# Two passes over the edges in place of one, and node stages whose engines overlap, in a four-layer graph network

### What is the reference?

```python
h = jnp.maximum(_layernorm(x, axis=-1), 0.0)
x = x + _L0_gnn_ref(h, edge_index, edge_weight, edge_weight_n2, ...)  # Wh = h @ W + b; sums by src
h = jnp.maximum(_layernorm(x, axis=-1), 0.0)
x = x + _L1_gnn_ref(h, edge_index, edge_attr_64, ...)   # agg = mean of edge_attr_64 by dst, then
                                                        # relu(.@W0+b0), relu(.@W1+b1), .@W2+b2
h = jnp.maximum(_layernorm(x, axis=-1), 0.0)
x = x + _L2_gnn_ref(h, src, dst, ...)                   # maximum by src, two batch norms over edges
h = jnp.maximum(_layernorm(x, axis=-1), 0.0)
x = x + _L3_gnn_ref(h, edge_index, edge_weight, edge_attr_16, ...)  # sums of 128 by src, perceptron
```

### What does the change do?

The sort and aggregation become two stages. `count_and_aggregate` makes the histogram and, beside it, the sums by destination of the first 269 of 403 units; `place_edges` places all 403 and sums the last 134, one for three placed. A tile now takes edge r of each of the 128 partitions' own stretches of 1611, so the numbers are loaded as they lie and nothing is turned. In the look-up the histogram's matmul now comes ahead of the look-up's. The nodes' part of layer 0 runs at the start, while the tables are zeroed. The record unpacking runs beside layer 0's row scatter. The partial tables and the breaks are made beside layer 0's fetch. A projection's rows are scattered batch by batch as they come, and layer 3's two projections are one of 256 columns. The perceptron holds two buffers of all and lets successive batches overlap.

```diff
+            act.wait_ge(step, 2)
+            for source, place in zip((c.src, c.dst, c.edge_weight, c.edge_weight_n2), c.raw_i + c.raw_w):
+                act.dma_start(place[:, 0:ROWS], source[0:P * ROWS].rearrange("(p r) -> p r", p=P))\
+                   .then_inc(c.edges_in, 16)
+                act.dma_start(place[0:LASTP, ROWS:CT], source[P * ROWS:E].rearrange("(p r) -> p r", r=1))\
+                   .then_inc(c.edges_in, 16)
+            act.wait_ge(step, 4)
             for t in range(TABLES):
-                sp.dma_start(c.agg_parts[t].rearrange("(p r) d -> p (r d)", p=P), zeros[:, :]).then_inc(filled, 16)
-            sp.dma_start(c.same[0:EP, :].rearrange("(p r) o -> p (r o)", p=P), units[:, :]).then_inc(filled, 16)
-            sp.wait_ge(filled, 16 * (TABLES + 1))
-            sp.wait_ge(x_in, 32)
+                act.dma_start(c.agg_parts[t].rearrange("(p r) d -> p (r d)", p=P), c.zeros[:, :])\
+                   .then_inc(c.tables_zero, 16)
+            act.dma_start(c.same[0:EP, :].rearrange("(p r) o -> p (r o)", p=P), c.units[:, :])\
+               .then_inc(c.tables_zero, 16)
+            act.dma_start(c.records[SU * UE:EP, :].rearrange("(p r) d -> p (r d)", p=P), c.zeros[:, 0:T * RW])\
+               .then_inc(c.tables_zero, 16)
...
+def rows_of_unit(table, u, full=T):
+
+    return table[0:P * ROWS, :].rearrange("(p r) d -> p r d", p=P)[:, bass.ds(u * T, full), :]
...
+def count_and_aggregate(c, KF, KB, start):
...
+            def spread_dst(g):
+                pe.wait_ge(S["staged"], g.n + 1)
+                if g.late(2):
+                    pe.wait_ge(S["same_made"], g.n - 1)
+                for k in range(T):
+                    for f in range(2):
+                        mm = t.matmul(dst_row[g.s % 2][:, k * P:(k + 1) * P], kb[g.s % 2][:, f, k:k + 1].to_broadcast([P, P]),
+                                      c.identb[:, :], start=(f == 0), stop=(f == 1))
+                mm.then_inc(S["dst_up"], 1)
+
+            def sum_up(g):
+                pe.wait_ge(S["same_made"], g.n + 1)
+                pe.wait_ge(S[f"attr_in{g.s}"], 16 * (g.q + 1) + (16 if last_unit(g) else 0))
+                if g.late(2):
+                    pe.wait_ge(S["sums_copied"], g.n - 1)
+                for k in range(T):
+                    mm = t.matmul(total[g.s % 2][:, k * (D + 1):(k + 1) * (D + 1)], same[g.s % 2][:, k, :],
+                                  attr[g.s][:, k, :], start=True, stop=True)
+                mm.then_inc(S["summed"], 1)
+
+            def count(m):
+                pe.wait_ge(S["hots_made"], m.n + 1)
+                for k in range(T):
+                    mm = t.matmul(h, hot_hi[m.s % 3][:, k, :], hot_lo[m.s % 3][:, k, :], start=False, stop=True,
+                                  skip_group_check=True)
+                mm.then_inc(S["counted"], 1)
+
+            def body(i):
+                for s in range(4):
+                    spread_dst(At(i, s, 4) + 1)
+                    sum_up(At(i, s, 4))
+                    count(At(i, s, 6))
+                for s in range(4, 6):
+                    count(At(i, s, 6))
+
+            spread_dst(at(0, 4))
+            body(0)
+            with pe.Fori(1, AQ) as i:
+                body(i)
+            sum_up(at(AU - 1, 4))
+            count(at(SU - 1, 6))
+            t.matmul(h, zb[:, 0:HI], zb[:, 0:LO], start=False, stop=True, skip_group_check=True)\
+                .then_inc(S["totals"], 1)
...
+            def unit(g):
+                st = Steps(dve, S["step"], PER * g.n)
+                dst = KF[:, 2, tiles(unit_of(g))]
+                dve.wait_ge(S["dst_up"], g.n + 1)
+                if g.late(2):
+                    dve.wait_ge(S["summed"], g.n - 1)
+                v.tensor_tensor(same[g.s % 2][:, :, :], dst_row[g.s % 2][:, :].rearrange("p (k e) -> p k e", k=T),
+                                spread(dst, P), ALU.is_equal).then_inc(S["same_made"], 1)
+                dve.wait_ge(S["same_made"], g.n + 1)
+                for k in range(T):
+
+                    last = v.tensor_tensor_reduce(junk[:, k, :], same[g.s % 2][:, k, :], c.below[:, :], 1.0, 0.0, ALU.mult,
+                                                  ALU.add, dup[:, k:k + 1])
+                last.then_inc(S["dup_made"], 1)
+                st.run(v.tensor_tensor(t0[:, :], c.spare_row[:, :], dst, ALU.subtract))
+                dve.wait_ge(S["dup_made"], g.n + 1)
+                st.run(v.scalar_tensor_tensor(t0[:, :], dup[:, :], 0.0, t0[:, :], ALU.is_gt, ALU.mult))
+                if g.late(4):
+                    landed(dve, g, 4)
+                v.tensor_tensor(row[g.s][:, :], t0[:, :], dst, ALU.add).then_inc(S["row_made"], 1)
+                assert st.n == PER
+
+            def hots(m):
+                if m.late(3):
+                    dve.wait_ge(S["counted"], m.n - 2)
+                v.tensor_tensor(hot_hi[m.s % 3][:, :, :], spread(KB[:, 0, tiles(m.n)], HI),
+                                spread_mid(c.count_hi[:, :], T), ALU.is_equal)
+                v.tensor_tensor(hot_lo[m.s % 3][:, :, :], spread(KB[:, 1, tiles(m.n)], LO),
+                                spread_mid(c.count_lo[:, :], T), ALU.is_equal).then_inc(S["hots_made"], 1)
+
+            def body(i):
+                for s in range(4):
+                    unit(At(i, s, 4))
+                    hots(At(i, s, 6))
+                for s in range(4, 6):
+                    hots(At(i, s, 6))
+
+            body(0)
+            with dve.Fori(1, AQ) as i:
+                body(i)
+            unit(at(AU - 1, 4))
+            hots(at(SU - 1, 6))
+
+            st = Steps(dve, S["step"], PER * AU)
...
+        @block.gpsimd
+        def _(pool):
+            def unit(g):
+                pool.wait_ge(S["sums_copied"], g.n + 1)
+                pool.wait_ge(S["row_made"], g.n + 1)
+                if g.late(2):
+                    landed(pool, g, 2)
+                waited(pool, S["pool_waited"])
+                for k in range(T):
+                    n = T * (g.s % 2) + k
+                    nc.gpsimd.indirect_dma_start(
+                        c.agg_parts[n], bass.IndirectOffsetOnAxis(row[g.s][:, k:k + 1], 0), sums[g.s][:, k, :],
+                        None, compute_op=ALU.add).then_inc(tables_out[n], 16)
+
+            pool.wait_ge(c.tables_zero, 16 * (TABLES + 2))
+
+            def body(i):
+                for s in range(4):
+                    unit(At(i, s, 4))
+
+            body(0)
+            with pool.Fori(1, AQ) as i:
+                body(i)
+            unit(at(AU - 1, 4))
+            for n in range(TABLES):
...
+def place_edges(c, KF, KB, start):
...
+            def tables(r):
+                for k in range(T):
+
+                    act.wait_ge(S["added"], T * r.n + k + 2)
+                    if k or r.late(1):
+                        act.wait_ge(S["picked"], T * r.n + k)
+                    a.copy(table[(k + 1) % 2][:, :], hist[0:HI, 0:LO]).then_inc(S["hist_copied"], 1)
+
...
+            def look_up(r):
+                pe.wait_ge(S["pick_made"], r.n + 1)
+                if r.late(1):
+                    pe.wait_ge(S["picks_read"], r.n)
+                for k in range(T):
+
+                    pe.wait_ge(S["hist_copied"], T * r.n + k + 1)
+                    t.matmul(h, hot_hi[r.s][:, k, :], hot_lo[r.s][:, k, :], start=False, stop=True,
+                             skip_group_check=True).then_inc(S["added"], 1)
+                    t.matmul(picks[:, k * LO:(k + 1) * LO], pick[r.s][:, k * P:(k + 1) * P],
+                             table[k % 2][:, :], start=True, stop=True).then_inc(S["picked"], 1)
+
...
+            def body(i):
+                for s in range(3):
+                    r = At(i, s, 3)
+                    spread_rows(r + 1)
+                    if s == 0:
+                        spread_dst(i)
+                    look_up(r)
+                    if s == 2:
+                        sum_up(i)
...
+            def body(i):
+                for s in range(3):
+                    r = At(i, s, 3)
+                    ready(r + 1)
+                    settle(r)
+                    if s == 1:
+                        unit(i)
...
+            def send(r):
+                pool.wait_ge(S["place_made"], r.n + 1)
+                pool.wait_ge(S["rec_filled"], r.n + 1)
+                pool.wait_ge(S[f"rec_in{r.s}"], 16 * (r.q + 1) + (16 if isinstance(r.q, int) and r.n == SU - 1 else 0))
+                waited(pool, S["pool_waited"])
+                for k in range(T):
+                    nc.gpsimd.indirect_dma_start(
+                        c.records, bass.IndirectOffsetOnAxis(place[r.s][:, k:k + 1], 0), rec[r.s][:, k, :],
+                        None).then_inc(S[f"rec_out{r.s}"], 16)
...
+            def add(i):
+                pool.wait_ge(S["sums_copied"], i + 1)
+                pool.wait_ge(S["row_made"], i + 1)
+                if used(i):
                     for k in range(T):
-
-                        if used(i):
```

(160 more changed lines are left out.)

1004 lines of the change are left out of this document (535 added, 469 removed).

### What did one profiled run look like?

The page is one execution under the profiler, slowest core; times in us unless marked ns, Lnnn a source line. Parts: engine busy times, 40 slices in busy tenths (PEclk is TensorE's granted clock), DMA queues, the critical chain, the costliest instruction groups (busy, mean ns, idle before and its releaser), DMA issues. The chain is left out here.

```text
span 13844.6 us, 171907 instructions
## 1 busy us (share of the span) xinstructions
PE 7380.7 (53%) x38142; PEld 6048.6 (44%) x38142; DVE 6270.3 (45%) x18525; ACT 2390.4 (17%) x6618; POOL 9308.3 (67%) x8457
## 2 busy tenths in 40 slices
PE   3655555555555555336666644111112728888886
PEld 2444444444444444236666642111111425555553
DVE  5744444444444444225555542222223835555552
ACT  0011111111111111001111110000000614444442
POOL 0288888888888888457777751777775027777774
PEclk9999999999999999955565655555555959999996
DMA  1133333333333333243333321333333916666663
GB/s 57 22 58 57 59 57 59 57 59 57 58 58 57 59 57 59 32 108 99 99 100 99 101 65 61 93 92 91 93 92 104 314 51 174 177 181 174 179 177 81
DMA packets 1540429, 1290.96 MB, mean 93 GB/s; under 512 B 922639, under 2 KB 1117156, under 8 KB 1537966
## 3 DMA queue, kind: packets, MB, share of 16 engines
q1 hardware_dynamic: 943742, 728.42, 18.9%
q0 software_dynamic: 451200, 297.17, 15.7%
q10 hardware_dynamic: 145440, 264.83, 5.2%
HBM read 762.72 MB, written 526.79 MB: 93 GB/s over the span
## 5 line engine op out<-in xcount | busy, mean ns | idle before, releaser
L655 POOL DMA_INDIRECT agg_part<-sums,row x1616 | 2533.4, 1568 | 1078.3 <-ACT rec L502 586.5
L547 PE MATMUL picks<-hist_now,pick 104*128 104x64 f32 x3232 | 1091.5, 441 | 1994.0 <-ACT hist_now L507 1953.1
L1933 POOL DMA_INDIRECT l_q<-node_wide,l_idx x1616 | 1682.8, 1041 | 548.8 <-issue 459.7
L1003 POOL DMA_INDIRECT l_q<-normed_rows,l_idx x1616 | 1641.4, 1016 | 575.8 <-issue 492.1
L658 POOL DMA_INDIRECT records<-rec,place x1616 | 1577.7, 976 | 492.6 <-issue 492.6
L1484 POOL DMA_INDIRECT l_q<-node_rows,l_idx x1616 | 1524.7, 943 | 508.9 <-issue 492.2
L547 PEld LDWEIGHTS picks<-hist_now,pick 104*128 104x128 f32 x3232 | 829.4, 317 | 2180.9 <-ACT hist_now L507 2161.8
L1505 PE MATMUL l_qt<-ident,l_q 128*128 128x128 f32 x808 | 225.4, 435 | 1622.3 <-DMA l_q<-node_rows,l_idx 1622.3
L614 DVE CUSTOM_DVE_ANT_0 junk<-picks,shot_lo 128x64 f32<-128x64 f32 x1616 | 265.8, 221 | 1563.6 <-PE picks L547 1563.6
L1551 DVE TENSOR_TENSOR_SCAN l_a<-l_marks,l_a,l_vt 128x512 f32<-128x512 bf16 x202 | 258.5, 1280 | 1446.8 <-PE l_qt L1505 1446.8
L1505 PEld LDWEIGHTS l_qt<-ident,l_q 128*128 128x128 f32 x808 | 144.7, 217 | 1703.1 <-DMA l_q<-node_rows,l_idx 1703.1
(11 more groups left out here) (345 smaller groups left out, 17753.0 us busy)
## 6 DMA issues: line engine op xcount, KB each, us to landing
src_wide<-row_zeros SPq DMA_DIRECT2D x404, 256.0 KB
l_vr<-src_rows SPq DMA_DIRECT2D x404, 256.0 KB, 3.3
l_vr<-src_wide SPq DMA_DIRECT2D x404, 256.0 KB
seg_wide<-l_ob ACTq DMA_DIRECT2D x404, 256.0 KB
src_rows<-row_zeros SPq DMA_DIRECT2D x404, 128.0 KB
l_marks<-same_as_before SPq DMA_DIRECT2D x404, 128.0 KB, 3.1
seg_rows<-l_ob ACTq DMA_DIRECT2D x202, 256.0 KB, 2.1
u_dram<-l_u ACTq DMA_DIRECT2D x202, 256.0 KB, 2.8
```

The costliest lines, as they stand in the source:

```text
L547: t.matmul(picks[:, k * LO:(k + 1) * LO], pick[s][:, k * P:(k + 1) * P], table[k % 2][:, :], start=True, stop=True).then_inc(S["picked"], 1)
L655: nc.gpsimd.indirect_dma_start(c.agg_parts[n], bass.IndirectOffsetOnAxis(row[s][:, k:k + 1], 0), sums[s][:, k, :], None, compute_op=ALU.ad ...
L1003: nc.gpsimd.indirect_dma_start(q[g.s][:, k, h * (D + 1):(h + 1) * (D + 1)], None, c.normed_rows[h], bass.IndirectOffsetOnAxis(idx[g.s // 2 ...
L1933: nc.gpsimd.indirect_dma_start(q[g.s][:, k, :], None, c.node_wide, bass.IndirectOffsetOnAxis(idx[g.s // 2][:, g.s2 * T + k:g.s2 * T + k + ...
```

### What were the times without the change?

| what | us |
|---|---|
| time, median of 3 | 13815.9 |
| profiled execution: time / span | 13846.36 / 13844.6 |
| edges laid out and counted | from the start to 574 |
| sort and aggregation, first to last indirect DMA | 574 to 5685 |
| node work of layer 0, row scatter, unpacking | 5685 to 6027 |
| end of layer 0's edges, fetch of its sums from 8195 | to 8261 |
| partial tables added, alone | 8302 to 8358 |
| perceptron of layer 1 (13 batches) | 8363 to 8483 |
| projection of layer 2, then row scatter, then marks | 8517 to 8640 |
| two projections of layer 3 with the scatter between, store | 11280 to 11441 |
| perceptron of layer 3 (13 batches) | 13713 to 13832 |

### What did the forecast say?

The prediction took GpSimd's descriptors to set the sort's pace and gathers the edge stages'. Gains of 557 (up to layer 0's edges), 50, 45, 76 and 40 sum to 768 us, hence about 13,050 us, range 12,930 to 13,240.

### What happened to the run time?

Run time went down by 6.0%.

| | before | after |
|---|---|---|
| time, median | 13820.9 us (4 runs) | 12993.2 us (4 runs) |
| ratio, 95% interval | | 0.9403 (0.9389 to 0.9418) |
| span of the profiled execution | 13844.6 us | 12989.0 us |

What follows compares the result with a forecast made beforehand.

Steps and rivals of the forecast that it cites:

- Layer 0's first gather: Start of layer 0's edges, forecast near 5470 us instead of 6027, 557 us gained.
- The new front: Start of the kernel, put at 215 us: loads and constants 20, layer 0's node work 155, layout 35.
- The 1076 adds: First sort stage: 269 units of adds to the tables, with counting hidden under them, were to take 2012 us.
- Placing: Second sort stage: 403 x 5.12 + 134 x 7.48 = 3065 us, paced by GpSimd at 7.6 us for a unit.
- The change of stage: Between the two sort stages, from adding to placing: 25 us.
- The scatter with the unpacking: Layer 0's row scatter with the record unpacking beneath it: 145 us instead of 187.
- The danger named: In placing, a unit held at the old 12.6 us: placing 5090 us, whole about 15,070; slower given 0.04.
- wait of 1951 us: TensorE's idle time before the change, waiting for the histogram's copy between every two look-ups in the sort.
- bound by TensorE both together give about 40: Perceptrons of layers 1 and 3: a batch of 9.2 us falls to TensorE's busy 7.0 and 8.0, gaining about 40.
- Partial sums beside the fetch: Node stage after layer 0's edges: making the partial sums during the fetch gains 50 us.
- Layers 2 and 3 ahead of their edges: Node stages: layer 2's marks and overlapped scatter gain about 45 us; layer 3's stage falls from 161 to about 85, 76 gained.
- The edge stages: The layers' edge stages stay as they are, paced by GpSimd's gathers.

### Why the prediction held, and where a step of it failed

**The main cause: GpSimd was already full, and work that stood ahead of it went beneath it.** The forecast said that GpSimd's descriptors set the pace of sort and aggregation, that the split keeps their number and price, and that only what ran while GpSimd stood idle could be won. The traces agree: 3232 adds and record scatters before and 3224 after, an add at 1.57 to 1.60 us and a scatter at 0.98, each with a gap of 0.30. First and last starts of both kinds and of layer 0's row scatter, before:

```profile
L655 POOL DMA_INDIRECT agg_part<-sums,row x1616: 1557/1569/1861, 574.1 to 5681.9; - x180
L658 POOL DMA_INDIRECT records<-rec,place x1616: 972/977/1369, 576.3 to 5683.8; - x180
...
L795 POOL DMA_INDIRECT src_rows<-l0n_wh,first_pair x52: 954/958/961, 5813.7 to 5942.4; - x52
```

and after:

```profile
L583 POOL DMA_INDIRECT agg_part<-ag_sums,ag_row x1076: 1547/1560/1981, 181.2 to 2224.6; - x180
...
L875 POOL DMA_INDIRECT records<-pl_rec,pl_place x1612: 954/958/1210, 2241.1 to 5314.4; - x180
...
L1192 POOL DMA_INDIRECT src_rows<-l0n_wh,first_pair x52: 952/958/1318, 5324.3 to 5454.1; - x52
```

Layer 0's first gather came at 5468 us instead of 6028, 561 us of the 856 between the two traces; forecast were 557. The 561 come in four parts. The first add starts at 181 us instead of 574, which gives 393. From the sort's last scatter to the first row scatter pass 10 us instead of 130, since layer 0's node work had moved to the front, which gives 120. From the first row scatter to the first gather pass 143 us instead of 215, since the records are unpacked beneath the scatter, which gives 71. And the sort itself took 5133 us instead of 5110, which costs 23. With the whole old front alone put back (constants, layout, counting, the one-stage sort, and the node work behind it) the kernel took 13483.9 us against 12993.2. With only the counting taken out from beside the adds it took 13275.6 us: the first add moved from 181 to 519 us.

**The terms inside.** The new front was put at 215 us and took 181. The 1076 adds were put at 1.87 us each, 2012 in all, and took 1.90, 2045 in all (181 to 2226): counting beside them stretches each by 37 ns, which went away when it was taken out. Placing was put at 3065 us and took 3074. The change of stage was put at 25 us and took 15. The scatter with the unpacking was put at 145 and took 143 from its first scatter to the first gather, behind 9 us that the sum did not have. These errors (34, 10 and 2 us too much, 33, 9 and 9 too little) nearly cancelled, and that they did is luck: 5462 us in all were forecast and 5468 measured. The 187 us that the forecast gave for the same scatter and unpacking before were misread, the trace has 215; the sum, which adds up the new times, does not use them.

**The danger named, a placing chain that holds a unit at 12.6 us, did not come.** Three units take 22.9 us, against 22.8 for GpSimd's descriptors (12 scatters at 1.28 and 4 adds at 1.87). That this is owed to the order, with the histogram's matmul ahead of the look-up's so that ScalarE copies the histogram while the look-up runs, was not tried: no run kept the old order of the two matmuls in the split sort. So the wait of 1951 us may have had to go, for placing no longer has 12.6 us for a unit but 7.6.

**The step that failed: "bound by TensorE both together give about 40".** It took TensorE's busy time in the perceptrons, 7.0 and 8.0 us for a batch, as a floor (the second by a slip: 98.2 us in 13 batches are 7.6). TensorE does set the pace of the staggered perceptron, but its busy time was no fixed floor. Those rows were taken at a granted clock of 0.50, and the clock is not independent of the change. Staggered, a batch took 3.6 and 4.2 us at a granted clock of 0.96 and 0.93, TensorE being busy for 47.2 of 48 and 55.1 of 59 us; a 512-column matmul took 0.64 us at the median instead of 1.09, and the two perceptrons gained 67 and 57 us, 124 in place of 40. With the serial perceptron put back the clock was 0.50 again and the kernel took 13095.9 us, 103 more; the two perceptrons then took 110 us each from the first to the last result instead of 43 and 50. With the same serial perceptron and useless bf16 matmuls in TensorE's waits, the clock was 0.98 and 0.99, they took 73 and 74 us, and the kernel 12993.2: of 127 us, at least 74 are clock and at most 53 overlap. The Trainium skill, page "TensorE: Matmul & The Clock Gate", section "What's actually happening", says that the gate sets the clock by how busy TensorE has been. The fillers agree with it. Busy time as the trace counts it does not tell the level by itself, though: layer 2's projection, 37.6 of 38 us busy, ran at 0.50 in the kernel after.

```profile
7832.00:7870.00 38.00, 37.59 (x153) 29.35 (x151) 8.68 (x13) 7.54 (x13) 25.91 (x27) 0.50 0.06 23
```

**Partial sums beside the fetch: right in mechanism, too large by half.** Forecast were 50 us; the stretch from layer 0's first fetch to the first result of the perceptron shrank by 28. What was lost is in the fetch itself. In the groups of after (mean ns behind the comma):

```profile
L1127 POOL DMA_INDIRECT l0e_agg<-seg_rows,last_pair x52 | 71.5, 1374 | 43.8 <-PEq L1118 28.2 <-issue 15.5
L1159 DVE TENSOR_TENSOR l_total<-l_total,l_part 128x3380 f32<-128x3380 f32 x7 | 25.8, 3680 | 17.7 <-DMA l_part<-agg_part 17.7
```

In the groups of before:

```profile
L828 POOL DMA_INDIRECT l0n_h<-seg_rows,last_pair x52 | 49.1, 943 | 43.9 <-PEq L824 28.4 <-issue 15.5
```

52 gathers at 1374 instead of 943 ns are 22 us. The timeline of after shows which:

```profile
7612.52 0.95 POOL L1127 DMA_INDIRECT l0e_agg<-seg_rows,last_pair  x1 [0.30 <-issue]
7613.56 3.68 DVE L1159 TENSOR_TENSOR l_total<-l_total,l_part 128x3380 f32<-128x3380 f32 x1 [2.71 <-DMA l_part<-agg_part]
7613.77 4.28 POOL L1127 DMA_INDIRECT l0e_agg<-seg_rows,last_pair  x1 [0.30 <-issue]
...
7618.16 3.68 DVE L1159 TENSOR_TENSOR l_total<-l_total,l_part 128x3380 f32<-128x3380 f32 x1 [0.92 <-DMA l_part<-agg_part]
7618.35 4.30 POOL L1127 DMA_INDIRECT l0e_agg<-seg_rows,last_pair  x1 [0.30 <-issue]
7622.96 0.94 POOL L1127 DMA_INDIRECT l0e_agg<-seg_rows,last_pair  x1 [0.30 <-issue]
```

Each gather begun while VectorE adds a partial table takes 3.4 to 4.3 us and ends 0.8 us after the add does. These seven make 20 of the 22 us. Three more took 1.2, 1.3 and 2.4 us, beside a tensor-scalar instruction, a cast and a copy of VectorE that have one tensor as input each; the other 42 take 0.94. So GpSimd, which the forecast had as undisturbed, stood still for each add. The Trainium skill, page "SBUF — State Buffer", section "Who interferes with whom", says that a VectorE instruction with two inputs in SBUF contends with GpSimd instructions that read SBUF, for a port they share; the timeline agrees, since these adds have two such inputs and the gathers read their indices there. The loads beside them are a poorer cause, since the gathers between two adds took 0.94 us while as much was loaded (321 GB/s from 7635.5 to 7638.4 us, 327 from 7613 to 7623); but no run separates the two, and that it is the port is argued.

**Layers 2 and 3 ahead of their edges** were forecast at 45 and 76 us and gave 45 and 78. The edge stages, "as they are", moved by 31, 1 and -10 us. The 10 lie within the 46 us by which layer 3's edge stage differs among profiles of one code. Of the 31, the front put back returned 19, by a way that stays open.

The sum: 768 + 84 (perceptrons) + 31 (layer 0's edges) + 4 (up to its first gather) - 22 (partial sums) - 10 (layer 3's edges) + 1 (the rest) = 856 us between the traces. The medians lie only 828 apart, since the profiled execution of before was 25.5 us above its median and that of after 2.5 below. So the total came within 60 us of the forecast although the perceptrons gave three times their 40.

### What carries over to other kernels?

When one engine's queue is full from end to end, count its instructions before and after a change: here 3224 of 3232 descriptor batches stayed, so all that could be won was its idle time before and behind them, and a wait of 1951 us on another engine had cost nothing. A busy time of TensorE read at a granted clock of 0.50 is no floor: a change that closes its gaps can halve it, and a few useless matmuls in the waits of the serial perceptron gave more than half of what staggering it gave. Long VectorE adds with two SBUF inputs were no free work beside GpSimd's descriptors: seven of them gave back 20 of some 50 us.

### What did the runs show of the hardware?

The clock that a profile shows is not always a speed. In the kernel after, the whole placing stage is shown at 0.50; in a second run of the same kernel it is shown at 1.00. Windows of the first and, in the second fence, of the other run:

```profile
2241.00:5315.00 3074.00, 1945.96 (x11758) 1758.33 (x11757) 1656.24 (x9635) 569.80 (x2674) 2419.52 (x2148) 0.50 0.20 21
```

```profile
2241.00:5315.00 3074.00, 1945.57 (x11750) 1759.24 (x11749) 1654.20 (x9628) 568.03 (x2672) 2417.52 (x2147) 1.00 0.20 21
```

Not only is the stage as long, which GpSimd explains; TensorE's own busy time is the same to 0.4 us in 1946. It would be wrong to conclude that the level does not matter to narrow matmuls. Here is one kind, 64 columns of fp32 with a weight load for each, in layer 0's node work of the kernel after, shown at 1.00:

```profile
60.00:98.00 38.00, 37.20 (x156) 30.07 (x156) 5.52 (x13) 7.59 (x14) 0.00 (x0) 1.00 0.00 0
L965 PE MATMUL pj_res<-l0n_w,pj_ht x104: 417/417/473, 61.8 to 96.8; 64*128 64x64 f32 x104
```

in layer 1's perceptron before, at 0.50:

```profile
L1359 PE MATMUL mlp_res<-l_w,mlp_got x104: 417/418/473, 8370.3 to 8481.8; 64*128 64x64 f32 x104
```

and in the same perceptron after, at 0.96:

```profile
L1734 PE MATMUL mlp_res<-l_w,mlp_got x104: 272/272/472, 7751.5 to 7795.1; 64*128 64x64 f32 x104
```

The narrow matmul gains from the higher level too, 272 ns instead of 418, and the 1.00 of the first stages goes with the duration of the lower one. The traces hold the reason: the first record of the clock lies at 2250 us in the first run and at 5326 us in the other, and where there is no record the profile shows 1.00. So the placing stage most likely ran at the lower level in both, and a level is to be trusted only beside the duration of a known matmul.
